# Selective scan: the input term made by TensorE from diagonal blocks, the C rows broadcast from DRAM

## The edit

TensorE makes the product of du and B itself. B of a chunk is turned so that positions lie on partitions, and for each state and block of 128 positions a diagonal block D is built from it, by ScalarE and in part by GpSimd. du is turned as well and is the weight; weight times D leaves du x B of a tile in PSUM in four matmuls of 128 columns. The scan reads this from PSUM and the decay from SBUF. In layer 0 the four directions of a chunk follow one another and share delta, B and D. C is written to DRAM and read back by a DMA that broadcasts two rows over the partitions. The loop over chunks is unrolled, and the second order of the image is read by strides instead of from a copy.

```diff
-            def bc(s, it, n, par):
...
-                e.matmul(ps[:, B0 + n % 2, :], pick[:, n:n + 1].to_broadcast([NSPLIT, P]), split[:, par, :], start=True, stop=True).then_inc(b_ready, 1)
-                e.wait_ge(c_ready, at(it, n - 1, NS))
-                e.matmul(ps[:, CB, :], pick[:, NS + n:NS + n + 1].to_broadcast([NSPLIT, P]), split[:, par, :], start=True, stop=True).then_inc(c_psum, 1)
+            def turn_du(s, st, prepped):
...
+                for j in range(4):
+                    for h in range(2):
+                        m = e.transpose(ps[:, M0 + j // 2, (j % 2) * 2 * P + h * P:(j % 2) * 2 * P + h * P + P],
+                                        du[:, h, j * P:j * P + P], ident[:, :])
+                m.then_inc(dut_ps, 1)
+            def inputs(s, ly, st, n):
+
+                e, it = s.e, st.it
...
+                for h in range(2):
+                    j = it * TILES + 2 * n + h
+                    if j >= NB:
+                        e.wait_ge(scan_done, j - NB + 1)
+                    for x in range(4):
+                        y = 3 - x if st.turn_b else x
+                        m = e.matmul(ps[:, B0 + j % NB, x * P:x * P + P], duT[:, it % 2, y, h, :], D[:, n, y, :],
+                                     start=True, stop=True)
+                    m.then_inc(b_ready, 1)
+            def ysum(s, ly, st, n):
...
+                if n == NS // 2:
+                    s.kept(ly, st)
+                for h in range(2):
+                    e.wait_ge(g_done, 2 * i + h + 1)
+                    m = e.matmul(ps[:, Y0 + h, :], ident[:, :], G[:, 2 * (i % NGS) + h, :], start=(n == 0), stop=(n == NS - 1))
+                m.then_inc(ysum_done, 1)
...
+                    for n in range(NS):
+                        if n + 1 < NS:
+                            s.inputs(ly, st, n + 1)
+                        elif nx:
+                            s.inputs(ly, nx, 0)
...
+                        if nx and n == 11:
+                            s.turn_du(nx, done)
+                        if n >= 2:
+                            s.ysum(ly, st, n - 2)
...
         class Act:
+            def diagonal(s, ly, st, n):
...
+                for x in range(4):
+                    i = e.activation(D[:, n, x, :], anti[:, :] if st.turn_b else ident[:, :], ACT.Copy,
+                                     scale=BTs[:, p % 2, NS * x + n:NS * x + n + 1])
+                i.then_inc(d_act, 1)
...
-                    e.activation(Cs[:, n % NC, :], ps[:, CB, :], ACT.Copy).then_inc(c_ready, 1)
...
         class Dve:
-            def mult(s, it, j, par):
...
-                e.tensor_tensor(dbu[:, j % ND, :], du[:, par, h, :], ps[:, B0 + n % 2, :], ALU.mult).then_inc(dbu_done, 1)
+            def scan(s, ly, st, n, h):
...
+                e.tensor_tensor_scan(H[:, 2 * (i % NHS) + h, :], decay[:, j % NA, :], ps[:, B0 + j % NB, :], first,
                                      ALU.mult, ALU.add).then_inc(scan_done, 1)
...
         class Pool:
+            def weigh(s, st, n):
...
+                for h in range(2):
+                    e.wait_ge(scan_done, 2 * i + h + 1)
+                    e.tensor_tensor(G[:, 2 * (i % NGS) + h, :], H[:, 2 * (i % NHS) + h, :], c, ALU.mult).then_inc(g_done, 1)
...
+        class Sync:
...
+            def load_c(s, st, q):
...
+                x = 2 * (g % NCS)
+                e.dma_start(Cs[:, x:x + 2, :], cdram[st.p % 2][2 * q:2 * q + 2, :].partition_broadcast(P)).then_inc(c_ready[g % NCS], 16)
...
-            def second_order(h):
...
-                    e.activation(dst, src, ACT.Copy).then_inc(v_done, 1)
```

More of the change, by code:

```diff
@@ L79, in program, with region, whole @@
         xT = sb("xT", [P, L])
-        V = sb("V", [P, 2, 2, L])
+        V = sb("V", [P, 2, L])
         ypad = sb("ypad", [P, 2, PW * PW])
         Y = ypad[:, :, 0:L]
[L85 to L99, removed]
+        skip = ypad[:, :, L:L + 2 * P].rearrange("p d (h e) -> p d h e", h=2)
+        dall = sb("dall", [P, 2])
+        sizes = dict(D=NS * T, Cs=2 * NCS * T, delta=4 * T, tmp=4 * T, H=2 * NHS * T, G=2 * NGS * T, a=NA * T,
+                     duT=4 * T, du=2 * T, cr=T, BTs=2 * 4 * NS, carry=K * TILES)
+        arena = sb("arena", [P, sum(sizes.values())])
+        starts, total = {}, 0
+        for name, words in sizes.items():
+            starts[name] = total
+            total += words
+        def region(name, words, skipped=0):
+            return arena[:, starts[name] + skipped:starts[name] + skipped + words]
+        def whole(name):
+            return region(name, sizes[name])
+        D = whole("D").rearrange("p (n j t) -> p n j t", n=NS, j=4)
+        Cs = whole("Cs").rearrange("p (n t) -> p n t", t=T)
+        delta = whole("delta").rearrange("p (a h t) -> p a h t", a=2, h=2)
+        tmp = whole("tmp").rearrange("p (a h t) -> p a h t", a=2, h=2)
+        H = whole("H").rearrange("p (n t) -> p n t", t=T)
+        G = whole("G").rearrange("p (n t) -> p n t", t=T)
+        decay = whole("a").rearrange("p (n t) -> p n t", t=T)
+        duT = whole("duT").rearrange("p (a j h d) -> p a j h d", a=2, j=4, h=2)
+        du = whole("du").rearrange("p (h t) -> p h t", h=2)
+        cr = whole("cr")
+        BTs = whole("BTs").rearrange("p (a x) -> p a x", a=2)
+        carry = whole("carry").rearrange("p (k x) -> p k x", k=K)
+        f_bias = region("du", L // I8)
         row_bias = sb("row_bias", [P, A16])
@@ L113, in program @@
         rden = sb("rden", [P, 2])
-        a_xn, a_g = V[:, 0, 0, :], V[:, 0, 1, :]
+        a_xn, a_g = V[:, 0, :], V[:, 1, :]
         tok = ypad[:, 0, 0:32 * (P + 1)].rearrange("p (j d) -> p j d", j=32)
[L116 to L126, removed]
+        tanh = [region("D", PASS, i * PASS) for i in range(4)]
+        tanh += [region("Cs", PASS, i * PASS) for i in range(3)] + [region("H", PASS)]
+        scores = whole("duT")
+        scoresT = whole("G")
+        att = region("a", P)
+        sel = region("a", 2 * T, T).rearrange("p (n t) -> p n t", t=T)
+        Gf = whole("G")
         used = [0]
@@ L209, in barrier, with turned @@
             settled(e)
[L212 to L224, removed]
+        def turned(v):
+            return v[:, :, ::-1] if len(v.shape) == 3 else v[:, ::-1]
         def image(k, c):
@@ L229, in image, with order, __init__, plan @@
                 a = c * T if k == 0 else (NCH - 1) * T - c * T
-                return Y[:, :, ds(a, T)].rearrange("p s (a b) -> p s a b", a=ROWS)
+                return Y[:, :, a:a + T].rearrange("p s (a b) -> p s a b", a=ROWS)
             a = c * ROWS if k == 1 else W - ROWS - c * ROWS
-            return Y.rearrange("p s (h w) -> p s w h", w=W)[:, :, ds(a, ROWS), :]
-        def kof(ly, k):
-            return k if lay[ly]["kk"] == K else 0
+            return Y.rearrange("p s (h w) -> p s w h", w=W)[:, :, a:a + ROWS, :]
+        def order(ly, k, c, h):
+            if k % 2 == 0:
+                return V[:, h, c * T:c * T + T]
+            if ly == 0:
+                return V[:, h, :].rearrange("p (h w) -> p w h", w=W)[:, c * ROWS:c * ROWS + ROWS, :]
+            return V[:, h, :].rearrange("p (a g h w) -> p g a w h", a=4, g=4, h=16)[:, c // 2, 2 * (c % 2):2 * (c % 2) + 2]
+        class Step:
+            def __init__(s, ly, it):
+                s.ly, s.it = ly, it
+                s.k, s.c = (it % K, it // K) if ly == 0 else (it // NCH, it % NCH)
+                s.p = it // K if ly == 0 else it
+                s.opens = it % K == 0 if ly == 0 else True
+                s.back = s.k >= 2
+                s.turn_b = ly == 1 and s.back
+                s.nat = NCH - 1 - s.c if s.back else s.c
+                s.last = s.c == NCH - 1
+                s.kw = s.k if ly == 1 else 0
+        def plan(ly):
+            return [Step(ly, it) for it in range(ITS)]
+        def prepared(ly, st):
+            nx = st.p + 1
+            if nx == (NCH if ly == 0 else ITS) or (ly == 0 and st.k != 2):
+                return None
+            return Step(ly, nx * K if ly == 0 else nx)
+        def built(ly, its, st, n):
+            if n >= 2:
+                nx = its[st.it + 1] if st.it + 1 < ITS else None
+                return (nx, n - 2) if nx and nx.opens else None
+            return (st, n + NS - 2) if st.it and st.opens else None
+        def by_pool(ly, p, n):
+            return n % 2 == 1 if p == 0 else ly == 1 and n % 4 == 3
+        def built_count(ly, p, n):
+            own = by_pool(ly, p, n)
+            return sum(1 for x in range(p * NS + n + 1) if by_pool(ly, x // NS, x % NS) == own)
         class Pe:
@@ L285, in ysum, with turn_b, dt @@
[L285 to L288, removed]
+            def turn_b(s, st):
+                e = s.e
+                e.wait_ge(cr_done, st.p + 1)
+                for j in range(4):
+                    m = e.matmul(ps[:, M0 + 1, NS * j:NS * j + NS], cr[0:32, j * P:j * P + P], ident[0:32, NS:2 * NS],
+                                 start=True, stop=True)
+                m.then_inc(bt_ps, 1)
```

(250 more changed lines are left out.)

471 lines of the change are left out of this document (155 added, 316 removed).

## The computation

```python
delta = softplus(dts @ w_dt + bias)
for i in range(L):                                  # h starts at 0
    dA = exp(delta[i][:, None] * A)                 # 256 x 16
    h = h * dA + (delta[i] * u[i])[:, None] * B[i][None, :]
    y[i] = (h * C[i][None, :]).sum(-1)
```

## The kernel as it stood

| | |
|---|---|
| measured, median of 2 runs | 23980.07 us (23979.61 to 23980.52) |
| span of the profiled execution | 23985.9 us |
| TensorE matmuls (PE) busy | 18255.0 us, 76% |
| VectorE (DVE) busy | 17363.4 us, 72% |
| ScalarE (ACT) busy | 15732.7 us, 66% |
| GpSimd (POOL) busy | 12168.9 us, 51% |
| DMA queues | 139.16 MB, mean 6 GB/s |
| granted TensorE clock, 1000 to 2500 us (mostly scan) | 0.95 |
| granted TensorE clock, 53.2 to 114.6 us (convolution) | 1.00 |
| DMA in the last slice of the span | 102 GB/s |

### Profiler output for the unedited kernel

The page is one execution under the profiler, slowest core; times in us unless marked ns, Lnnn a source line. Parts: engine busy times, 40 slices in busy tenths (PEclk is TensorE's granted clock), DMA queues, the critical chain, the costliest instruction groups (busy, mean ns, idle before and its releaser), DMA issues. The chain is left out here.

```text
span 23985.9 us, 264643 instructions
## 1 busy us (share of the span) xinstructions
PE 18255.0 (76%) x59652; PEld 6567.7 (27%) x59652; DVE 17363.4 (72%) x21544; ACT 15732.7 (66%) x20295; POOL 12168.9 (51%) x9115
## 2 busy tenths in 40 slices
PE   7887888766888788766788788876688877876666
PEld 2222222222222222222222222222222222222222
DVE  8998999304999899700899899930399989970022
ACT  5665666897666566699566566689766656669932
POOL 5775777101777477500577477710177747750000
PEclk9999999888999999988999999988899999998877
DMA  0000000000000000000000000000000000000022
GB/s 7 1 1 0 1 0 1 0 0 8 1 0 0 0 0 1 0 0 0 8 1 1 0 1 0 1 0 0 8 1 0 0 1 0 1 0 0 0 85 102
DMA packets 49202, 139.16 MB, mean 6 GB/s; under 512 B 9984, under 2 KB 11528, under 8 KB 44560
## 3 DMA queue, kind: packets, MB, share of 16 engines
q1 hardware_dynamic: 48144, 128.10, 1.5%
HBM read 102.93 MB, written 25.17 MB: 5 GB/s over the span
## 5 line engine op out<-in xcount | busy, mean ns | idle before, releaser
L514 POOL TENSOR_TENSOR G<-H,Cs 128x512 f32<-128x512 f32 x8192 | 10826.9, 1326 | 3736.4 <-DVE H L447 3671.1
L297 PE MATMUL ps<-G,ident 128*128 128x512 f32 x16384 | 9341.8, 670 | 3012.6 <-POOL G L514 2693.2
L447 DVE TENSOR_TENSOR_SCAN H<-ps,carry,dbu 128x512 f32<-128x512 f32 x8192 | 10493.2, 1281 | 109.8 <-ACT ps L398 89.3
L398 ACT ACTIVATE ps<-delta,na 128x512 f32<-128x512 f32 x8192 | 5639.7, 691 | 5586.2 <-DVE H L447 5495.7
L440 DVE TENSOR_TENSOR dbu<-du,ps 128x512 f32<-128x512 f32 x8192 | 5496.3, 671 | 145.8 <-issue 114.9
L297 PEld LDWEIGHTS ps<-G,ident 128*128 128x128 f32 x16384 | 2845.0, 202 | 8124.7 <-POOL G L514 7031.7
L1039 DVE COPY G<-ps 128x512 f32<-128x512 f32 x576 | 384.7, 689 | 4079.9 <-PE ps L957 4079.8
L1060 POOL TENSOR_TENSOR du<-du,before 128x512 f32<-128x512 f32 x128 | 148.4, 1159 | 5449.6 <-ACT du L1014 5449.6
L392 ACT ACTIVATE Cs<-ps 128x512 f32<-128x512 f32 x4096 | 2387.2, 583 | 382.3 <-PE ps L283 371.3
L1005 ACT ACTIVATE V<-V,row_bias 128x2048 f32<-128x2048 f32 (+3 forms) x1536 | 2290.3, 1563 | 137.9 <-PE ps L940 127.4
L940 PE MATMUL ps<-V,w2pick 128*32 128x512 f32 x9216 | 1396.9, 752 | 993.4 <-ACT du L1014 941.2
(11 more groups left out here) (213 smaller groups left out, 15903.6 us busy)
## 6 DMA issues: line engine op xcount, KB each, us to landing
H<-in_u_dram SPq DMA_DIRECT2D x32, 1024.0 KB, 7.2
xT<-residual_dram SPq DMA_DIRECT2D x12, 2048.0 KB, 7.9
residual_dram<-xT SPq DMA_DIRECT2D x8, 2048.0 KB, 7.6
delta<-in_u_dram SPq DMA_DIRECT2D x16, 1024.0 KB, 9.0
du<-in_u_dram SPq DMA_DIRECT2D x16, 1024.0 KB, 6.9
xT<-in_xT_dram SPq DMA_DIRECT2D x4, 2048.0 KB, 9.0
out_dram<-xT SPq DMA_DIRECT2D x4, 2048.0 KB, 6.3
win<-in_win_dram SPq DMA_DIRECT2D x2, 256.0 KB
```

Of the source, the lines that this page charges most:

```text
L297: e.matmul(ps[:, Y0 + h, :], ident[:, :], G[:, j % NG, :], start=(n == 0), stop=(n == NS - 1)).then_inc(ysum_done, 1)
L398: e.activation(ps[:, A0 + j % 2, :], delta[:, par, h, :], ACT.Exp, scale=w["na"][:, kof(ly, k), h, n:n + 1]).then_inc(a_ready, 1)
L447: e.tensor_tensor_scan(H[:, j % NH, :], ps[:, A0 + j % 2, :], dbu[:, j % ND, :], carry[:, j:j + 1], ALU.mult, ALU.add).then_inc(scan_done, 1)
L514: e.tensor_tensor(G[:, j % NG, :], H[:, j % NH, :], Cs[:, n % NC, :], ALU.mult).then_inc(g_done, 1)
```

## Expected

TensorE was taken to bound the scan stage, at 16,500 us against 17,300 us for VectorE before: 23,980 - 800 - 160 (fronts) + 200 (gaps and filling) = 23,220 us, range 22,750 to 23,950.

## Timing with the edit

The edit cost 8.7% of the run time.

The changed kernel took 26063.9 us (median of 2 runs, 26062.38 to 26065.42) against 23980.07 us before: 1.0871 times as long, 95% interval 1.0839 to 1.0902. It is 2,084 us slower.

What follows compares the result with a forecast made beforehand.

Steps and rivals of the forecast that it cites:

- That TensorE would become the limit, and its price: Scan stage: TensorE becomes the limit at 1.79 us a tile, 64.4 us a chunk, 16,500 us at full clock.
- The price of the stage before: Scan stage before the change: VectorE sets the pace, 1281 ns scan plus 671 ns multiplication a tile, about 17,300 us.
- The allowance of 200 us for gaps: Whole kernel: 200 us added for gaps and for filling the pipeline.
- The rival: Scan stage: TensorE keeps 0.95 clock, bubbles between small matmuls; stage 17,700 us, kernel 24,300 us; given little weight.
- The savings outside the scan: Eight fronts: the second image copy and the start of y save an estimated 20 us in each, 160 us.

## Afterwards

### Why the prediction was wrong

The main cause: with the change TensorE paces the scan stage, at 1.75 us a tile, which is what VectorE needed before (1.77 us). So taking the multiplication off VectorE bought nothing, and what TensorE does besides in a chunk, with a wait of its own, came on top. A chunk of 32 tiles took 61.3 us before; it takes 66.6 us in the first layer and 73.4 us in the second, 2,223 us more over the run, of which the stages around the scan give about 140 us back. That wait is the larger part of the loss, 1,349 us; with it taken out the kernel was still 735 us slower than before. With the blocks and the turned du in bf16, and nothing else altered, TensorE's state of two tiles took 2.22 us instead of 3.50 and the kernel 22,680 us instead of 26,064: its throughput was the limit.

The forecast was 23,220 us, 2,844 us too low. Some 1,610 us of this is the price it gave the stage before the change, some 1,170 us are gaps in TensorE's work beyond the 200 us that it allowed; the rest is small.

**That TensorE would become the limit, and its price: right.** The forecast was 1.79 us a tile from the pitch of matmuls in bursts; 1.75 us was measured. With the wait for du, described below, taken out, the scan stage took 16,551 us over four images, from first to last scan (4 x (1,954.8 + 2,182.9)); forecast were 16,500 us. That the sum is so close is in part luck: a chunk was forecast at 62.4 us in the first layer and 66.4 us in the second and took 61.1 and 68.2, some waits for VectorE included, so the errors cancel.

**The price of the stage before: the step that failed.** The forecast added the durations of VectorE's two operations, 1281 and 671 ns, to 1.95 us a tile, and reached 17,300 us for the stage. It took about 15,690 us: 256 chunks of 61.3 us. The timeline of VectorE before shows the reason:

```profile
3002.18 1.27 DVE L447 TENSOR_TENSOR_SCAN H<-ps,carry,dbu 128x512 f32<-128x512 f32 x1
3003.38 0.66 DVE L440 TENSOR_TENSOR dbu<-du,ps 128x512 f32<-128x512 f32 x1
3003.95 1.27 DVE L447 TENSOR_TENSOR_SCAN H<-ps,carry,dbu 128x512 f32<-128x512 f32 x1
3005.15 0.66 DVE L440 TENSOR_TENSOR dbu<-du,ps 128x512 f32<-128x512 f32 x1
```

The multiplication starts at 3003.38, before the scan's record ends at 3003.45, and the next scan before the multiplication's ends. From multiplication to multiplication it is 1.77 us, not 1.95. For TensorE the forecast took pitches from a burst, the time from one start to the next; for VectorE it did not, and so compared a pitch with a sum of durations. Those 1,600 us turned a loss into a gain: 16,500 us on TensorE against 15,690 us on VectorE is slower, whatever happens at the hand-overs. The profile held a hint: the scans and multiplications alone add up to 15,990 us of durations, more than the stage took from its first to its last scan.

**The allowance of 200 us for gaps: the second step that failed.** Once a chunk TensorE waits for the next du, 3.6 us in the mean. GpSimd multiplies it only after its products of state 10, which wait for TensorE's sum of state 8; TensorE asks for it 1.8 us after that sum. The granted clock is lower behind most of these waits: in one chunk it was 0.58, and the four sums there took 3.18 instead of 1.88 us. Moving the turn of du two states later took 1,349 us off (24,715 us), 5.3 us a chunk, and no gap was left at that place. This is 65% of the loss; the other 735 us remain. In the first layer a chunk then takes 61.1 us, as before; in the second 68.2, since projection, B, dt and skip sums come in each chunk there. In the stage that is 860 us more than before the change. Some 230 us of them, by the waits in the trace, are a second late hand-over, which the later turn left in place and no run took out: at 160 places VectorE's softplus waits about 5 us for GpSimd, no scan runs in that time, and TensorE then stands some 1.5 us until a scan frees its buffer. What remains then is TensorE's own work.

**What was feared: not seen.** The rival was that TensorE keeps a granted clock of 0.95 and that bubbles come between the small matmuls, 24,300 us (its own stage of 17,700 us would add up to 24,420). No bubbles came: the B matmuls and sums followed one another at a granted clock of 1.00 for 53 us, and the gaps there were are the waits for other engines told above. C from DRAM streamed at 70 GB/s in that stretch and no wait for it shows.

**The savings outside the scan: as forecast,** about 140 us against 160. But reading the second order by strides, in place of the copy, costs TensorE about as much inside the stage. A projection that reads V without a step takes 1.91 us, one that reads it at a step 3.60 us:

```profile
2754.66 1.91 PE L302 MATMUL ps<-V,wx 128*40 128x512 f32 x4
...
3355.22 3.60 PE L302 MATMUL ps<-V,wx 128*40 128x512 f32 x4
```

Some 64 such projections and 64 pairs of skip-sum records, each pair 1.71 us instead of 0.86, make some 160 us over the run. This is an estimate from these rows; no run took the strides out.

**Was VectorE's relief worth having?** Yes: with half of its multiplication left out, the old kernel took 22,539 us, 1,438 us less. The relief was real, and the fp32 matmuls that paid for it cost as much.

### What to carry to other kernels

Before work moves from one engine to another, measure both by the same yardstick: start to start in a dense stretch, never a sum of durations on one side and a pitch on the other; the first and last record of a stage check the sum. Then lay out the receiving engine's whole period, with the work that it already does once per chunk, because at equal cost per tile that is what decides. And a value that passes through three engines once per period should be asked for as late as its use allows: here two states later were worth 1,349 us, 5%.

### What was not expected of the hardware

Matmuls whose moving operand is read from SBUF at a step of 256 bytes ran at half the speed in this kernel. The image sums of direction 1 (L355, from 1047.31 to 1050.72 us, granted clock 1.00) took 3.41 us for four records, 0.85 us each, where contiguous ones take 0.43 (L370). SBUF — State Buffer in the Trainium skill, section "Door 1: The DMA port swizzle", says that an access pays when each element lies in another 16-byte line; the trace agrees in direction, and shows a factor of two here.

Behind a wait of 3.35 us, from 1054.40 us on, TensorE's granted clock was 0.58 for 2.7 us, though it had been 1.00 for the 9 us of dense work before. TensorE: Matmul & The Clock Gate in the Trainium skill, Part 1, says that an idle engine falls to 1.2 GHz and rises again under load; this wait agrees, with 0.58 behind it and 1.00 later. But not every wait did this. Of the 248 waits for du in the scan stage, 234 have sums behind them that took over 2.3 us, and 14 have sums of 1.88 us, such as this one, as long as the first:

```profile
2736.12 1.09 PE L327 MATMUL ps<-ident,arena 128*128 128x128 f32 x8 [3.35 <-POOL arena L613]
2737.05 1.88 PE L370 MATMUL ps<-arena,ident 128*128 128x512 f32 x4
```

What sets the two kinds apart was not tried.

VectorE's softplus maximum over 128 x 1024 elements took 1269 ns before and takes 2240 ns after, with the same shape and type, at 160 places. Its group on the page, then its neighbours, in the changed kernel and then in the one with bf16 blocks:

```profile
L535 DVE TENSOR_TENSOR arena<-arena 128x1024 f32<-128x1024 f32 x160 | 358.4, 2240 | 866.0 <-POOL arena L597 866.0
```

```profile
1114.45 3.47 POOL L635 TENSOR_TENSOR arena<-arena 128x512 f32<-128x512 f32 x2
1114.52 2.27 DVE L535 TENSOR_TENSOR arena<-arena 128x1024 f32<-128x1024 f32 x1 [4.92 <-POOL arena L597]
```

```profile
1100.99 2.50 POOL L635 TENSOR_TENSOR arena<-arena 128x512 f32<-128x512 f32 x2
1101.08 3.48 DVE L535 TENSOR_TENSOR arena<-arena 128x1024 f32<-128x1024 f32 x1 [4.83 <-POOL arena L597]
```

In the first, the two GpSimd products beside it take 3.47 us instead of 2.50. In the second they keep their 2.50 us, and VectorE's record is 1.2 us longer. That fits two engines that take turns, but it was not tested. It adds some 155 us to VectorE, and VectorE's time is not all spare here: the wait of 4.92 us and this record hold up the scans, and TensorE then waits 1.43 us for one, at 1118.04 us.
